# Latent attention: softmax division moved from the probabilities to the attention output

## The diff under test

- `v` gets a 65th column for each head, which is filled with ones once at the start of the stage by GpSimd.
- The exponentials are no longer summed by ScalarE (`accum_out` goes), nor divided by VectorE before they are turned: TensorE turns `probs` itself.
- In the product with `v` the two operands change places. The turned exponentials are the weights and `v` with its ones is the moving operand, so the 64 queries lie on the partitions and the 65th column is the sum of the exponentials.
- VectorE takes the reciprocal of that column and multiplies the 64 others by it (`o_rows`), at lag 9.
- At lag 10 TensorE turns `o_rows` with two 128x128 transposes into the bank `ps_vp`, and ScalarE copies them to `oT`, where VectorE copied the product before. The bank thus has three uses in a step. The last tile's output product stands one step later.
- The rows of `Wout` are put in the order of heads that the transposes give.
- Throughout the kernel, some pairs of semaphores of VectorE's normalisation steps are merged into one that counts further.

```diff
-    LAST_OUT = G + 9
+    LAST_OUT = G + 10
...
-    v = m.sb("v", [P, 4, HALF])
+    v = m.sb("v", [P, 4, 8, D1S])
...
+        pool.memset(v[:], 1.0).then_inc(ready, 1)
...
-            act.copy(v[:, g % 4], ps_vp[:]).then_inc(v_copied, 1)
+            act.copy(v[:, g % 4, :, 0:D1], ps_vp[:].rearrange("p (h d) -> p h d", d=D1)).then_inc(v_copied, 1)
             act.wait_ge(peaks_done, g + 1)
             if g >= 2:
-                act.wait_ge(probs_normed, g - 1)
+                act.wait_ge(probs_turned, g - 1)
             for u in range(4):
                 act.activation(probs[:, b, u], ps_s[:, u * P:(u + 1) * P], ACT.Exp,
-                               bias=neg_peak[:, b, u:u + 1],
-                               accum_out=sums[:, b, u:u + 1]).then_inc(probs_done, 1)
+                               bias=neg_peak[:, b, u:u + 1]).then_inc(probs_done, 1)
+        if live(s, 10, G):
...
+            act.wait_ge(o_turned, g + 1)
+            if g % 4 == 0 and t >= 2:
+                act.wait_ge(y_made, t - 1)
+            act.copy(oT[:, t % 2, 4 * half:4 * half + 4, q, :],
+                     ps_vp[:, 0:4 * S].rearrange("p (u n) -> p u n", u=4)).then_inc(o_copied, 1)
...
-        if live(s, 8, G):
-            g, b = s - 8, s % 2
-            dve.wait_ge(probs_done, 4 * (g + 1))
-            dve.reciprocal(rsum[:, b], sums[:, b]).then_inc(rsum_done, 1)
...
-            dve.tensor_tensor(probs_n[:, b], probs[:, b],
-                              rsum[:, b].rearrange("p (u o) -> p u o", o=1).broadcast_to([P, 4, P]),
-                              ALU.mult).then_inc(probs_normed, 1)
...
             dve.wait_ge(o_made, g + 1)
-            if g % 4 == 0 and t >= 2:
-                dve.wait_ge(y_made, t - 1)
-            dve.tensor_copy(oT[:, t % 2, 4 * half:4 * half + 4, q, :],
-                            ps_o[:, 0:4 * S].rearrange("p (u n) -> p u n", u=4)).then_inc(o_copied, 1)
...
+            dve.reciprocal(rsum[:, b], o_ps[:, :, D1]).then_inc(rsum_done, 1)
+            dve.wait_ge(rsum_done, g + 1)
...
+            dve.tensor_tensor(o_rows[:, b], o_ps[:, :, 0:D1],
+                              rsum[:, b].rearrange("p (u o) -> p u o", o=1).broadcast_to([P, 4, D1]),
+                              ALU.mult).then_inc(o_normed, 1)
...
-                pe.wait_ge(o_copied, g)
+                pe.wait_ge(o_normed, g)
             for u in range(4):
                 for h in range(2):
-                    mm = pe.matmul(ps_o[h * D1:(h + 1) * D1, u * S:(u + 1) * S],
-                                   v[:, g % 4, u * P + h * D1:u * P + (h + 1) * D1],
-                                   probsT[:, b, u, h * S:(h + 1) * S], start=True, stop=True)
+                    mm = pe.matmul(o_ps[h * S:(h + 1) * S, u, :], probsT[:, b, u, h * S:(h + 1) * S],
+                                   v[:, g % 4, 2 * u + h, :], start=True, stop=True)
...
+        if live(s, 10, G):
+
+            g, b = s - 10, s % 2
+            pe.wait_ge(o_normed, g + 1)
+            pe.wait_ge(v_copied, min(g + 4, G))
+            pe.wait_ge(probsT_copied, min(g + 2, G))
+            if g >= 1:
+                pe.wait_ge(o_copied, g)
+            for pair in range(2):
+                mm = pe.transpose(ps_vp[:, pair * P:(pair + 1) * P],
+                                  o_rows[:, b, 2 * pair:2 * pair + 2, :].rearrange("p u n -> p (u n)"), c.ident[:])
+            mm.then_inc(o_turned, 1)
...
-            pe.wait_ge(probs_normed, g + 1)
+            pe.wait_ge(probs_done, 4 * (g + 1))
 
             pe.wait_ge(v_copied, min(g + 2, G))
+            if g >= 2:
+                pe.wait_ge(o_copied, g - 1)
             for u in range(4):
-                mm = pe.transpose(ps_vp[:, u * P:(u + 1) * P], probs_n[:, b, u], c.ident[:])
+                mm = pe.transpose(ps_vp[:, u * P:(u + 1) * P], probs[:, b, u], c.ident[:])
             mm.then_inc(probs_turned, 1)
```

More of the change, by code:

```diff
@@ L233, in causal_attention @@
     raw_in = [m.sem(f"raw_in{k}") for k in range(UN)]
-    (w_qkv_in, w_og_in, bv_turned, b_out_done, w_high_done, w_low_done, norm2_steps, eps2_added,
+    (w_qkv_in, w_og_in, bv_turned, b_out_done, w_high_done, w_low_done, norm2_steps,
      rstd2_done, z2_done, z2_turned, z2_copied, high_done, low_done, logits_made, logits_copied) = (m.sem(n) for n in (
         "w_qkv_in", "w_og_in", "bv_turned", "b_out_done", "w_high_done", "w_low_done", "norm2_steps",
-        "eps2_added", "rstd2_done", "z2_done", "z2_turned", "z2_copied", "high_done", "low_done", "logits_made",
+        "rstd2_done", "z2_done", "z2_turned", "z2_copied", "high_done", "low_done", "logits_made",
         "logits_copied"))
-    (v_cleared, norm_steps, eps_added, rstd_done, z_done, xc_turned, xc_copied, qkv_made,
+    (v_cleared, norm_steps, rstd_done, z_done, xc_turned, xc_copied, qkv_made,
      qk_copied, v_copied, k_widened, scores_done, peaks_done, below_done, probs_done,
      probs_turned, probsT_copied, pv_done, rsum_done, o_done, o_turned, oT_copied, out_made,
-     x_done, context_steps, context_eps_added, context_rstd_done, z_stored) = (m.sem(n) for n in (
-        "v_cleared", "norm_steps", "eps_added", "rstd_done", "z_done", "xc_turned",
+     x_done, context_steps, context_rstd_done, z_stored) = (m.sem(n) for n in (
+        "v_cleared", "norm_steps", "rstd_done", "z_done", "xc_turned",
         "xc_copied", "qkv_made", "qk_copied", "v_copied", "k_widened",
@@ L246, in causal_attention @@
         "probsT_copied", "pv_done", "rsum_done", "o_done", "o_turned", "oT_copied",
-        "out_made", "x_done", "context_steps", "context_eps_added", "context_rstd_done", "z_stored"))
+        "out_made", "x_done", "context_steps", "context_rstd_done", "z_stored"))
     def tiles(array, first, count):
@@ L354, in vector @@
                 t, b = s, s % 2
-                dve.wait_ge(norm_steps, 2 * t + 1)
+                dve.wait_ge(norm_steps, 3 * t + 1)
                 dve.bn_aggr(mean_var[:, b, :], stats[:, b, :]).then_inc(norm_steps, 1)
-                dve.wait_ge(norm_steps, 2 * (t + 1))
-                dve.tensor_scalar(var_eps[:, b, :], mean_var[:, b, 1:2], EPS, None, ALU.add).then_inc(eps_added, 1)
+                dve.wait_ge(norm_steps, 3 * t + 2)
+                dve.tensor_scalar(var_eps[:, b, :], mean_var[:, b, 1:2], EPS, None, ALU.add).then_inc(norm_steps, 1)
             if live(s, 5):
                 t, b, kt = s - 5, (s - 5) % 2, (s - 5) % UN
-                dve.wait_ge(norm2_steps, 2 * t + 1)
+                dve.wait_ge(norm2_steps, 3 * t + 1)
                 dve.bn_aggr(mean_var2[:, kt, :], stats2[:, b, :]).then_inc(norm2_steps, 1)
-                dve.wait_ge(norm2_steps, 2 * (t + 1))
-                dve.tensor_scalar(var_eps2[:, b, :], mean_var2[:, kt, 1:2], EPS, None, ALU.add).then_inc(eps2_added, 1)
+                dve.wait_ge(norm2_steps, 3 * t + 2)
+                dve.tensor_scalar(var_eps2[:, b, :], mean_var2[:, kt, 1:2], EPS, None, ALU.add).then_inc(norm2_steps, 1)
             if live(s, 8):
@@ L407, in vector @@
         dve.wait_ge(context_steps, 2 * NT)
-        dve.tensor_scalar(context_var[:], context_mv[:, :, 1], EPS, None, ALU.add).then_inc(context_eps_added, 1)
+        dve.tensor_scalar(context_var[:], context_mv[:, :, 1], EPS, None, ALU.add).then_inc(context_steps, 1)
     def gpsimd(pool):
@@ L428, in gpsimd @@
                 t, b = s, s % 2
-                pool.wait_ge(eps_added, t + 1)
+                pool.wait_ge(norm_steps, 3 * (t + 1))
                 pool.tensor_tensor(rstd[:, b, :], var_eps[:, b, :], c.half_pow[:, 0:1], ALU.pow).then_inc(rstd_done, 1)
@@ L432, in gpsimd @@
                 t, b, kt = s - 5, (s - 5) % 2, (s - 5) % UN
-                pool.wait_ge(eps2_added, t + 1)
+                pool.wait_ge(norm2_steps, 3 * (t + 1))
                 pool.tensor_tensor(rstd2[:, kt, :], var_eps2[:, b, :], c.half_pow[:, 0:1],
@@ L437, in gpsimd @@
                 c.routing_constants(pool)
-        pool.wait_ge(context_eps_added, 1)
+        pool.wait_ge(context_steps, 2 * NT + 1)
         pool.tensor_tensor(context_rstd[:], context_var[:], c.half_pow[:, 0:NT], ALU.pow).then_inc(context_rstd_done, 1)
@@ L925, in perceiver @@
     OUT_LAG = 13
-    LAST_OUT = G + 9
+    LAST_OUT = G + 10
     FETCH = 2
-    probs, probs_n, probsT, oT = late
+    D1S = D1 + 1
+    probs, probsT, oT = late
     w_out = m.sb("w_out", [P, H1 // 2, D])
@@ L952, in perceiver @@
     q_diag = m.sb("q_diag", [P, 2, 4, 2, P])
-    v = m.sb("v", [P, 4, HALF])
+    v = m.sb("v", [P, 4, 8, D1S])
     neg_peak = m.sb("neg_peak", [P, 2, 4])
-    sums = m.sb("sums", [P, 2, 4])
     rsum = m.sb("rsum", [P, 2, 4])
+    o_rows = m.sb("o_rows", [P, 2, 4, D1])
     ps_kq, ps_s = banks[0:3], banks[3]
     ps_vp, ps_o, ps_t = banks[5:8]
+    o_ps = ps_o[:, 0:4 * D1S].rearrange("p (u n) -> p u n", n=D1S)
     w_in, fetched = m.sem("w_in"), [m.sem(f"fetched{b}") for b in range(FETCH)]
-    (context_normed, ready, added, norm_steps, eps_added, rstd_done, z_done, z_turned, zT_done,
```

(83 more changed lines are left out.)

4 lines of the change are left out of this document (1 added, 3 removed).

## The program it belongs to

```python
# x: latents (4,64,128) here 64 queries; context: 64 rows; h, d = 16, 64
q  = (ln @ Wq)                       # per head: 64 x 64
kv = concat([xn @ Wkv, ln @ Wkv])    # 128 keys
qn, kn = rmsnorm(q, qn_g) * d**-0.5, rmsnorm(k, kn_g)
sim  = einsum('bhid,bhjd->bhij', qn, kn)          # masked on the context keys
attn = softmax(sim)
out  = einsum('bhij,bhjd->bhid', attn, v)         # then heads side by side
return out @ Wout + bout
```

## Where the time went without the edit

| | us |
|---|---|
| time, median of 3 runs | 423.56 (422.82 to 426.23) |
| span of the profiled execution, slowest core | 421.1 |
| PE busy in the span | 328.1 (78%) |
| DVE busy | 297.4 (71%) |
| ACT busy | 259.3 (62%) |
| POOL busy | 203.2 (48%) |

### One profiled run, no edit

How to read it: one execution, slowest core, us unless ns; L and a number is a source line. 1 busy time by engine, 2 the same in 40 slices (tenths; PEclk the granted TensorE clock), 3 DMA queues, 4 the chain that set the end, 5 groups by cost and what they waited for, 6 DMA issues and landing times.

```text
span 421.1 us, 8359 instructions; the slowest of 8 cores (416.8 to 421.1 us)
## 1 busy us (share of the span) xinstructions
PE 328.1 (78%) x2735; PEld 222.8 (53%) x2735; DVE 297.4 (71%) x696; ACT 259.3 (62%) x676; POOL 203.2 (48%) x225
## 2 busy tenths in 40 slices
PE   0377998971179999915779999999999999989652
PEld 0234565551147777711446666667666766657531
DVE  3169996888838878723567777778898787775564
ACT  1236665554335666503689897896979798876332
POOL 4165575437163334016846575765667455430230
PEclk9988998985569999975899999999999999999875
DMA  7302212147122222010000000000000000000000
GB/s 165 147 0 59 85 53 91 48 115 237 57 45 53 57 51 47 26 31 12 15 0 15 0 15 2 14 1 15 2 5 16 2 9 1 2 8 3 6 6 19
DMA packets 12190, 16.13 MB, mean 38 GB/s; under 512 B 1923, under 2 KB 9222, under 8 KB 12150
## 3 DMA queue, kind: packets, MB, share of 16 engines
q1 hardware_dynamic: 8790, 12.07, 9.6%
q0 software_dynamic: 1248, 2.56, 3.1%
q10 hardware_dynamic: 2112, 0.99, 1.0%
HBM read 13.05 MB, written 2.56 MB: 37 GB/s over the span
## 4 chain that ended last, share of the span: by engine, by line
PE 45%; ACT 16%; issue 12%; DVE 11%; POOL 9%; DMA 5%; ACTq 1%; POOLq 0%; DVEq 0%
PE bank L1269 4%; ACT probs L1085 4%; PE bank L828 4%; PE bank L829 4%; POOL perceiver_rnorm L1047 4%; PE bank L830 4%; PE bank L1306 4%; DMA gate_cols<-gates 3%; ACT perceiver_q_diag L1070 3%; POOL attention_k_wide L418 3%; PE bank L856 2%; PE bank L1227 2%; PE bank L519 2%; PE bank L1207 2%; ACT perceiver_squares L1096 2%
## 5 line engine op out<-in xcount | busy, mean ns | idle before, releaser
L1047 POOL TENSOR_TENSOR perceiver_rnorm<-perceiver_square_sums,half_pow 128x8 f32<-128x8 f32 x48 | 82.9, 1736 | 43.0 <-DVE perceiver_square_sums L1190 42.7
L1190 DVE TENSOR_REDUCE perceiver_square_sums<-perceiver_squares 128x8 f32<-128x512 f32 x48 | 31.5, 681 | 32.0 <-ACT perceiver_squares L1096 28.1
L1085 ACT ACTIVATE probs<-bank,perceiver_neg_peak 128x128 f32<-128x128 f32 x128 | 45.7, 374 | 0.4
L808 POOL DMA_INDIRECT experts_rows_blk<-z_out,row_of x23 | 22.2, 963 | 36.2 <-PE bank L838 25.8
L1306 PE MATMUL bank<-perceiver_kT,perceiver_q_diag 128*128 128x128 f32 x256 | 35.4, 281 | 4.0 <-ACT probs L1085 3.5
L1169 DVE SCALAR_TENSOR_TENSOR perceiver_qk_n<-perceiver_rnorm,bank 128x512 f32<-128x512 f32 x48 | 31.8, 680 | 8.9 <-POOL perceiver_rnorm L1047 8.9
L1096 ACT ACTIVATE perceiver_squares<-bank 128x512 f32<-128x512 f32 x48 | 27.8, 619 | 14.2 <-PE bank L1197 14.2
L1306 PEld LDWEIGHTS bank<-perceiver_kT,perceiver_q_diag 128*128 128x128 f32 x256 | 31.1, 191 | 7.4 <-issue 6.4
L418 POOL TENSOR_TENSOR attention_k_wide<-attention_kT,head_mask 128x2048 f32<-128x2048 f32 x8 | 28.9, 3610 | 11.4 <-ACT attention_qT L489 11.4
L1195 PE MATMUL bank<-w_h,perceiver_z_h 128*128 128x512 bf16 x80 | 31.7, 396 | 2.2 <-POOL perceiver_z_l L1041 2.2
L1196 PE MATMUL bank<-w_l,perceiver_z_h 128*128 128x512 bf16 x80 | 31.6, 395 | 0.0
(11 more groups left out here) (250 smaller groups left out, 908.4 us busy)
## 6 DMA issues: line engine op xcount, KB each, us to landing
attention_raw<-split_w SPq DMA_DIRECT2D x16, 480.0 KB, 3.8
sorted_y<-experts_rows_blk SPq DMA_DIRECT2D x23, 64.0 KB, 1.6
ternary_raw<-tern_w SPq DMA_DIRECT2D x1, 768.0 KB, 6.2
z_out<-z_rows SPq DMA_DIRECT2D x8, 64.0 KB, 2.8
perceiver_w_out<-perc_out SPq DMA_DIRECT2D x1, 512.0 KB
out<-xres SPq DMA_DIRECT2D x8, 64.0 KB, 1.6
xres<-x ACTq DMA_DIRECT2D x1, 448.0 KB, 8.7
ctx_rows<-ctx ACTq DMA_DIRECT2D x1, 448.0 KB, 13.6
```

The costliest lines, as they stand in the source:

```text
L1047: pool.tensor_tensor(rnorm[:, b], square_sums[:, b], c.half_pow[:, 0:8], ALU.pow).then_inc(rnorm_done, 1)
L1085: act.activation(probs[:, b, u], ps_s[:, u * P:(u + 1) * P], ACT.Exp, bias=neg_peak[:, b, u:u + 1], accum_out=sums[:, b, u:u + 1]).then_in ...
L1190: dve.reduce_sum(square_sums[:, b], squares[:, b].rearrange("p (h d) -> p h d", d=D1), AX.X).then_inc(reduced, 1)
```

## Timing with the edit

Change in run time: +2.9%.

The changed kernel took 435.48 us (median; 434.1 to 437.1), against 423.98 us for the kernel before in the same comparison. The ratio is 1.0287 with a 95% interval of 1.0237 to 1.0337, so it is slower by 2.9%, some 12 us. The profiled span is 432.4 us, where it was 421.1 us. All eight cores are longer (426.1 to 432.4 us against 416.8 to 421.1 us) at the same mean granted clock, 0.90 to 0.92 before and after.

A forecast was written before the change was run, and what follows sets the result against it. The prediction took TensorE's order as the bound, with ScalarE close behind. Transposes 8, ScalarE's lighter load -4, one more end step 1 and a shorter way to the probabilities -1 made 4 us more: 427.5 us, range 418 to 434.

The forecast's parts named there:

- the wait: At the shared bank, the turned output's copy precedes turning the probabilities: 0.1 us every second step, under 2 us in all.
- one more step: At the end, one more step costs about 1 us, less what the shorter way to the probabilities saves.
- The transposes' size: On TensorE, two more transposes a step occupy about 0.25 us, 8 us over 32 steps.
- ScalarE's relief: ScalarE loses four accumulator reads, gains a copy: 0.3 us a step lighter, giving back about 4 of the 8 us.
- 8 - 4 + 1 - 1 = 4 us: Whole kernel: 8 transposes, minus 4 ScalarE's lighter load, plus 1 last step, minus 1 shorter way to the probabilities.
- The prediction's way to a faster kernel of 415 us: ScalarE's order sets the step; its 0.3 us comes off nearly whole, transposes fit TensorE's waits; faster by over 1%: chance 0.16.

## Looking back

### Why the prediction was wrong

The forecast was 427.5 us with a range of 418 to 434 us; the kernel took 435.48 us, against 423.98 us before. The direction was right and its size was not.

**The slowdown has two causes of about equal size: the waits that the third use of the shared PSUM bank brings, and the two added transposes a step.** With ScalarE copying the divided output as VectorE wrote it and not its turned form from the bank, so that ScalarE doesn't wait for its transposes and TensorE not for ScalarE's copy, the changed kernel took 428.57 us, 1.51% over the kernel before where it had been 2.87%: the waits are 1.36% of 424 us, 5.8 us. With the transposes left out too it took 424.74 us (1.0019), so they are 1.32%, 5.6 us; alone in the kernel before, two transposes a step cost 1.17%, 5.0 us. The intervals of the ratios make each of the first two good to about 3 us, so the times don't say which is larger. The traces' own measure, from the second tile's token transposes to the last output product as the mean of the eight cores, gives 6.9 us for the waits and 6.5 us for the transposes. What a bank of its own for the turned output would cost or save was not tested.

**The step that failed first: the wait was seen, sized too small, and left out of the sum.** The prediction said that the turned output must be copied, behind the exponentials, before the probabilities may be turned into the same bank, and put that at 0.1 us in every second step, under 2 us in all; then it left the term out of its sum. It cost 5.8 us. In the trace of the changed kernel the step of 239 to 242 us loses some 0.45 us there: the copy stands behind `v` and four exponentials in ScalarE's order, and TensorE has less work than usual ahead of the transposes that wait for it. Over the four steps from tile 5 to tile 6, taking the wait out gives 25.23 - 24.79 = 0.44 us; over those from tile 2 to tile 3, 22.43 - 21.58 = 0.85 us. What was missed besides is the end of the attention, when no projections of queries and keys are left to fill TensorE. There the way is a closed chain: output turned, copied by ScalarE, exponentials turned, copied by ScalarE, product with v. These waits of the changed kernel, 380 to 409 us, show it (engine, what it waits for, us in total, times, longest):

```profile
PE bank L1313 <- ACT oT L1097: 3.6, 5, 1.1
ACT probsT L1113 <- PE bank L1313: 3.6, 5, 0.8
```

Without the wait, the stretch from the last group of the last tile but one to the last output product took 3.0 us less. That is nearly half of the 6.9 us, from a part of the stage that the prediction read only as "one more step".

A rule that bears on this wait is in the Trainium skill, PSUM — Partial Sum Buffer, section "PSUM bank collisions raise a hardware error": two engines may not touch one bank in the same 32 partitions at once, whichever bytes they use, so accesses are ordered by bank. Here the two also overlap in columns, since the turned exponentials are written over the 256 columns that ScalarE's copy reads, so the wait is needed either way; by that rule other columns of the same bank would not have lifted it. No run here shows a collision, only the wait.

**The transposes' size was right, their sum too high.** Two were said to occupy 0.25 us, 8 us in 32 steps. They occupy 0.22 to 0.25 us from start to start in the rows. They cost 5.0 us alone in the kernel before and 5.6 us in the changed one, since not every step is TensorE's: with them alone the distance from tile 2 to tile 3 stayed at 21.4 us, and that from tile 5 to tile 6 rose by 0.72 us.

**ScalarE's relief was taken for too much a step.** It was put at 0.3 us a step. In the timelines the four exponentials with their accumulator reads took 1.39 us from start to the start of the next work, and 1.01 us without them. The first and last rows of one such place in the kernel before, and of one in the changed kernel (start us, us):

```profile
227.83 0.38 ACT L1085 ACTIVATE probs<-bank,perceiver_neg_peak 128x128 f32<-128x128 f32 x1
...
229.22 0.62 ACT L1096 ACTIVATE perceiver_squares<-bank 128x512 f32<-128x512 f32 x1
```

```profile
239.91 1.15 ACT L1088 ACTIVATE probs<-bank,perceiver_neg_peak 128x128 f32<-128x128 f32 x4
...
240.92 0.40 ACT L1097 COPY oT<-bank 128x256 f32<-128x256 f32 x1
241.20 0.61 ACT L1107 ACTIVATE perceiver_squares<-bank 128x512 f32<-128x512 f32 x1
```

The copy of the output takes 0.25 to 0.28 us by the same measure. That leaves 0.10 to 0.13 us a step. Even the whole 0.38 us, with the sums alone left out of the kernel before, was worth only 2.3 us in time (0.54%) and 4.3 us in the stretch (mean of the cores), so a third of it can't have given the 4 us. What the relief gave in the changed kernel was not measured by itself. What is left over is about 1.7 us: the 0.8 us of the changed kernel without waits and transposes, less the 2.5 us of the later end. Part of that goes with the clock: the first of the last two output products took 3.3 us in the kernel before, at a mean granted clock of 0.75, and 2.0 us in the changed kernel at the full clock.

**The end was put at 1 us and is 2.1 to 2.5 us.** The last output product one step later, alone in the kernel before, gave 426.62 us (1.0059, 1.0016 to 1.0102), 2.5 us more; 2.1 us of it lie behind that product, where the changed kernel has 2.2, and most of the rest went with a lower clock that the changed kernel did not have. It moves the last two tiles' feed-forward past work of the tile before, whose place is fixed: from the last tile's transpose to its second product it is 4.56 us, and was 2.83.

The sum in place of the predicted one, from the ratios: 5.8 (waits) + 5.6 (transposes) + 2.5 (end) - 1.7 (relief and clock) = 12.2 us, against 8 - 4 + 1 - 1 = 4 us. The last term is the remainder, so it makes the sum agree and is no test of it. The prediction's way to a faster kernel of 415 us, ScalarE's order as the true limit, held in the first tiles: there the kernel without the sums was 1.0 us shorter from tile to tile. The change profited little, as it put a copy and a wait where it took the reads away.

### What to carry to other kernels

When a change makes one PSUM bank serve a third producer in a software pipeline, write down the whole chain that the bank now closes, with everything that stands ahead of each copy in its engine's order, and time it in the step with the least other work and in the last steps, not in an average one. Work moved off an engine that isn't the limit, in exchange for more on another, is paid for in those stages where the other one is the limit: eight transposes cost 0.72 us of their 0.88 us late in this stage and nothing early in it. And moving the last piece of a stage by one step can reorder the next stage's pieces around work whose place is fixed.

### What the runs showed of the hardware

- An f32 transpose of 128x128 has a row of 273 ns (median), but two occupy 0.22 to 0.25 us together when they stand among other products. The Trainium skill, TensorE: Matmul & The Clock Gate, section "Part 4: PE-mode transpose", gives about 275 ns for one (of bf16) in a kernel's context; the row agrees, and what one occupies in a full TensorE, 0.11 to 0.12 us, is less than half of it.
- Reading the accumulator after an exponential of 128x128 has a row of 0.19 to 0.23 us that overlaps its neighbours; it costs 0.095 us from start to start: four exponentials take 1.39 us with their reads and 1.01 us without, and a quarter of the difference is 0.095 us.
- The granted clock repaid some of the slowdown at the end. Between the full clock (1.00, 2.4 GHz) and the lower level (0.50, 1.2 GHz) a mean says how long each was granted. The kernel before had TensorE idle for 2.31 us before 392.08, and then a mean granted clock of 0.75; there the first of its last two output products took 3.3 us, and 2.0 us in the changed kernel, whose clock stayed at full speed (stretch, us, busy us of PE, PEld, DVE, ACT and POOL with their instructions, granted clock, DMA share and GB/s; the kernel before, then the changed one):

```profile
390.00:395.00 5.00, 2.92 (x26) 2.75 (x27) 2.74 (x9) 1.06 (x4) 2.10 (x5) 0.75 0.05 13
```

```profile
390.00:395.00 5.00, 3.95 (x39) 2.78 (x39) 2.71 (x8) 2.70 (x8) 0.56 (x1) 1.00 0.00 0
```
